# Mamba layer: roots ahead of the weights' loads, and the first 512 rows' convolution moved from the scan into the preparation

**Profiler page.** How to read it: one execution, slowest core, us unless ns; L and a number is a source line. 1 busy time by engine, 2 the same in 40 slices (tenths; PEclk the granted TensorE clock), 3 DMA queues, 4 the chain that set the end, 5 groups by cost and what they waited for, 6 DMA issues and landing times. The chain is left out here.

```text
span 2399.2 us, 65338 instructions; the slowest of 8 cores (2378.4 to 2399.2 us)
## 1 busy us (share of the span) xinstructions
PE 2157.4 (90%) x28051; PEld 1910.7 (80%) x28051; DVE 2166.4 (90%) x3134; ACT 1861.7 (78%) x2608; POOL 378.9 (16%) x407
## 2 busy tenths in 40 slices
PE   4099999999999999999999999965699999969999
PEld 4099999999999999999999999965466666644455
DVE  6899999999999999999999999968699999976266
ACT  5499999999999999999999999845466666643122
POOL 0000000100100010010001001002377777720000
PEclk8599999999999999999999999985699999989999
DMA  8565666565666666666755756013000000039500
GB/s 258 168 195 188 203 199 198 195 209 182 202 193 199 202 199 196 212 191 193 209 191 183 215 179 187 2 49 112 0 1 1 1 1 1 1 121 318 192 3 7
DMA packets 125707, 345.43 MB, mean 144 GB/s; under 512 B 12949, under 2 KB 39829, under 8 KB 124138
## 3 DMA queue, kind: packets, MB, share of 16 engines
q1 hardware_dynamic: 121818, 339.46, 44.7%
q10 hardware_dynamic: 3600, 1.79, 0.5%
HBM read 336.35 MB, written 4.85 MB: 142 GB/s over the span
## 5 line engine op out<-in xcount | busy, mean ns | idle before, releaser
L697 ACT ACTIVATE att_side<-gat_left,gat_right 128x1024 fp8e4<-128x1024 f32 x1320 | 1385.3, 1136 | 35.4 <-DVE att_sel L791 34.5
L811 PE MATMUL att_ps_v<-gat_vals,att_sel 128*128 128x132 f16 x16384 | 1139.5, 221 | 101.1 <-DVE att_sel L791 88.1
L811 PEld LDWEIGHTS att_ps_v<-gat_vals,att_sel 128*128 128x128 fp8e4 x16384 | 1003.8, 97 | 112.1 <-DVE att_sel L791 104.4
L819 PE MATMUL att_ps_v<-gat_vals,gat_mask 128*128 128x132 f16 x8192 | 702.0, 220 | 0.0
L791 DVE TENSOR_TENSOR att_sel<-att_side,gat_mask 128x1024 uint32<-128x1024 uint32 x512 | 628.0, 1230 | 14.4 <-issue 3.3
L819 PEld LDWEIGHTS att_ps_v<-gat_vals,gat_mask 128*128 128x128 fp8e4 x8192 | 538.3, 96 | 0.0
L775 DVE TENSOR_SCALAR att_side<-gat_left,att_neg_right 128x1024 uint8<-128x1024 f32 x728 | 524.6, 754 | 0.0
L150 DVE TENSOR_SCALAR gat_mask<-gat_adjr 128x2048 uint8<-128x2048 f32 (+1 forms) x273 | 317.6, 1164 | 21.3 <-DMA gat_adjr<-in_adj_w_dram 15.1
L141 POOL TENSOR_TENSOR gat_adjr<-gat_adjr,gat_ident 128x128 f32<-128x128 f32 x64 | 58.0, 910 | 1434.5 <-DMA gat_adjr<-in_adj_w_dram 1434.5
L1325 DVE SCALAR_TENSOR_TENSOR scan_cv<-scan_raw,ssm_cw,scan_cv 128x512 f32<-128x512 f32 x144 | 149.2, 1036 | 10.7 <-ACT scan_raw L1243 8.9
L1723 ACT ACTIVATE gnn_th<-gnn_ps_h 128x512 f32<-128x512 f32 (+1 forms) x48 | 28.6, 596 | 96.7 <-PE gnn_ps_h L1928 94.0
(11 more groups left out here) (289 smaller groups left out, 2248.1 us busy)
## 6 DMA issues: line engine op xcount, KB each, us to landing
gat_adjr<-in_adj_w_dram SPq DMA_DIRECT2D x512, 512.0 KB, 4.9
gnn_adjr<-in_adj_own_dram SPq DMA_DIRECT2D x16, 2048.0 KB, 12.3
gat_left<-left_t SPq DMA_DIRECT2D x120, 128.0 KB, 5.8
gat_mask<-in_x_dram SPq DMA_DIRECT2D x4, 1024.0 KB, 12.3
att_d<-att_att SPq DMA_DIRECT2D x8, 512.0 KB, 5.5
rows_xr<-in_x_dram SPq DMA_DIRECT2D x4, 1024.0 KB, 11.9
gnn_w<-in_w_t_dram SPq DMA_DIRECT2D x2, 1364.0 KB
gat_left<-left_t ACTq DMA_DIRECT2D x8, 128.0 KB, 8.3
```

Source lines behind the costliest of these rows:

```text
L697: op = nc.scalar.activation(side[:, step % SIDE_RING, hh, j % ST, :], left[:, run % 2, hh, :], ACT.Sigmoid, bias=right[:, t, h:h + 1], sca ...
L811: nc.tensor.matmul(ps[:, b, hh * HC:(hh + 1) * HC], sel[:, step % SEL_RING, hh, i, b * P:(b + 1) * P].bitcast(F8), vals[:, k * ST + i, pai ...
L819: return nc.tensor.matmul(ps[:, b, 0:COLS].rearrange("p (h x) -> p h x", h=HP)[:, :, HC // 2:HC], masks.place(mask, w * NT + t).squeeze(1) ...
```

**Old kernel.**

| | before |
|---|---|
| time, median of 3 runs | 2397.04 us |
| the profiled execution's own time | 2401.07 us |
| its span, slowest core (core 3) | 2399.2 us |
| spans of the eight cores | 2378.4 to 2399.2 us |
| busy, share of the span: PE / DVE / ACT / POOL | 90% / 90% / 78% / 16% |
| PE clock granted, mean, core 3 | 0.947 |
| Mamba preparation, core 3 | 1609.2 to 1697.4 us |
| first matmul of the scan, core 3 | 1697.71 us |

**Task.**

```python
x = x + _L0_gnn_ref(_layernorm(x), adj, ...)        # ends in tanh(|v|) * v / |v|
x = x + mamba2_block(_layernorm(x)[None], ...)[0]

zxbcdt = x @ W_in
z, xBC, dt = jnp.split(zxbcdt, [D_INNER, D_INNER + CONV_DIM], axis=-1)    # 256, 384, 4
xp = jnp.pad(xBC, ((0, 0), (D_CONV - 1, 0), (0, 0)))
conv = conv_b + sum((xp[:, k:k + L, :] * conv_w[:, k] for k in range(D_CONV)))   # 4 taps
xBC = silu(conv)
xh, Bmat, Cmat = jnp.split(xBC, [D_INNER, D_INNER + D_STATE], axis=-1)
dt = softplus(dt + dt_bias)
A = -jnp.exp(A_log)
# in chunks of 128 rows: decays exp(cumsum(dt * A)), products inside a chunk,
# the state (64 x 256) carried from chunk to chunk
Y = (Y_diag + Y_off + xh * D[:, None]) * silu(z)
out = Y * rsqrt(mean(Y * Y) + EPS) * norm_w @ W_out @ W_lin + b_lin
```

**Change tried.** In the preparation, ScalarE takes the square root and the tanh of the attention's norms first and issues loads after that; six loads stay on its queue, and five that are needed late (`wot`, `wl`, `nw`, `dskip`, `brow`) go to the rows' queue, behind the second quarter. The halving of the convolution's weights comes after the first quarter's sums. The buffers and semaphores of the convolution now live through both blocks. TensorE projects the three groups of the first 512 rows after the turns of blocks 5 to 7, ScalarE takes them out of PSUM there, VectorE convolves them before the softplus and gates them among its steps; the product of the two output weights comes last. In the scan, slot 0's own preparation is now first, and only the groups of the second 512 rows that fall before slot 0 follow it.

```diff
                 def _(sp):
...
+                        if qt == 1:
+                            for to, value in ((wot[:, :], w_out_t), (wl[:, :], w_lin), (nw[:, :], norm_w),
+                                              (dskip[:, :], d_skip.partition_broadcast(P)),
+                                              (brow[:, :], b_lin.partition_broadcast(P))):
+                                sp.dma_start(to, value).then_inc(late_in, 16)
...
                 def _(act):
-                    for to, value in ((wz[:, :], w_zdt), (wx[:, :], w_xbc),
-                                      (cw[:, :, :], conv_w.rearrange("(g p) k -> p g k", p=P)), (cb[:, :], conv_b),
-                                      (dskip[:, :], d_skip.partition_broadcast(P)), (brow[:, :], b_lin.partition_broadcast(P)),
-                                      (dtb[:, :], dt_bias.partition_broadcast(P)), (al[:, :], a_log.partition_broadcast(P)),
-                                      (wot[:, :], w_out_t), (wl[:, :], w_lin), (nw[:, :], norm_w)):
-                        act.dma_start(to, value).then_inc(w_in, 16)
                     nc.scalar.activation(vn[:, :], square[:, :], ACT.Sqrt).then_inc(vn_root, 1)
                     act.wait_ge(vn_ready, 1)
                     nc.scalar.activation(tn[:, :], vn[:, :], ACT.Tanh).then_inc(tn_ready, 1)
+                    for to, value in ((wz[:, :], w_zdt), (wx[:, :], w_xbc),
+                                      (cw[:, :, :], conv_w.rearrange("(g p) k -> p g k", p=P)), (cb[:, :], conv_b),
+                                      (dtb[:, :], dt_bias.partition_broadcast(P)), (al[:, :], a_log.partition_broadcast(P))):
+                        act.dma_start(to, value).then_inc(w_in, 16)
...
+                        if FIRST_GROUP < b <= FIRST_GROUP + G:
+                            if b == FIRST_GROUP + 1:
+                                act.wait_ge(conv_weights, 2)
+                            take_group(act, 0, b - FIRST_GROUP - 1)
                     act.wait_ge(w_in, 16 * WEIGHTS)
                     nc.scalar.activation(al[:, :], al[:, :], ACT.Exp).then_inc(exps, 1)
+                    for g in range(G):
+                        tanh(act, 0, g)
...
                     for qt in range(Q):
                         add_rows(qt)
+                        if qt == 0:
+                            dve.wait_ge(w_in, 16 * WEIGHTS)
+                            nc.vector.tensor_scalar(cw[:, :, :], cw[:, :, :], 0.5, None, ALU.mult).then_inc(conv_weights, 1)
+                            nc.vector.tensor_scalar(cb[:, :], cb[:, :], 0.5, None, ALU.mult).then_inc(conv_weights, 1)
...
-                    dve.wait_ge(w_in, 16 * WEIGHTS)
-                    dve.wait_ge(wc_ps, 2)
-                    for g in range(2):
-                        link(nc.vector.tensor_scalar(wc[:, g, :], ps_w[:, g * C:(g + 1) * C], nw[:, g:g + 1], None,
-                                                     ALU.mult))
-
-                    link(nc.vector.tensor_scalar(cw[:, :, :], cw[:, :, :], 0.5, None, ALU.mult))
-                    link(nc.vector.tensor_scalar(cb[:, :], cb[:, :], 0.5, None, ALU.mult))
+                    dve.wait_ge(sem["cleared"], 2)
+                    for g in range(G):
+                        for step in convolve(dve, 0, g):
+                            step()
...
                     nc.vector.tensor_tensor(a, a, v, ALU.max).then_inc(arg_ready, 1)
+                    silu(dve, 0, 0)
...
                     link(nc.vector.tensor_scalar(al[:, :], al[:, :], -1.0, None, ALU.mult))
+                    silu(dve, 0, 1)
                     dve.wait_ge(exps, 3)
...
+                    silu(dve, 0, 2)
+                    dve.wait_ge(late_in, 16 * LATE)
+                    dve.wait_ge(wc_ps, 2)
+                    for g in range(2):
+                        nc.vector.tensor_scalar(wc[:, g, :], ps_w[:, g * C:(g + 1) * C], nw[:, g:g + 1], None, ALU.mult)
...
                 def _(pe):
                     pe.wait_ge(consts, 5)
-                    pe.wait_ge(w_in, 16 * WEIGHTS)
...
                     turn_rows(0)
+                    pe.wait_ge(w_in, 16 * WEIGHTS)
                     for b in range(NB):
                         if b + 1 < NB:
                             turn_rows(b + 1)
+                        if FIRST_GROUP <= b < FIRST_GROUP + G:
+                            project(pe, 0, b - FIRST_GROUP)
...
 # the scan: ScalarE; VectorE and TensorE likewise
-                    act.wait_ge(sem["cleared"], 2)
+                    prepare(0)
                     for n, g in due(-1, 0):
-                        take_group(n, g)
-                        if n == 0:
-                            tanh(n, g)
-                    prepare(0)
+                        if n > 0:
+                            take_group(act, n, g)
```

More of the change, by code:

```diff
@@ L879, in mamba_layer @@
         decay = k.sb("decay", [P, 3, NT, HM])
+        HALO = TAPS - 1
+        G = 3
+        raw = k.sb("raw", [P, 2, G, HALO + BLK])
+        cv = k.sb("cv", [P, G, BLK])
+        th = k.sb("th", [P, G, BLK])
+        xs = k.sb("xs", [P, 2, 2, BLK])
+        bt = k.sb("bt", [S, 2, BLK])
+        ct = k.sb("ct", [S, 2, BLK])
+        hs = k.sb("hs", [S, 2, DI])
+        ps_r = k.ps("r", [P, BLK])
+        names = ("raw_ps raw_ready conv_done tanh_done xs_ready seg_ps dal_ready exp_done g_ps x_ps "
+                 "gm_ready mx_ready xrow_ready xdt_ready xdec_ready xd_ready yd_ps st_ps hd_ready hs_ready "
+                 "z_ps zt_done zs_ready y_ready square_done yt_ps yt_ready out_ps yo_ready chain_conv "
+                 "off_ready chain_y chain_end cleared rooted var_ready").split()
@@ new lines, in mamba_layer, with first_slot, due, take_group @@
+        sem = {n: k.sem(n) for n in names}
+        AHEAD = 2
+        def first_slot(n, g):
+            return TB * (n - 1) - AHEAD + g
+        def due(slot, lag):
+            every = [(n, g) for n in range(NB) for g in range(G)]
+            if slot < 0:
+                return [v for v in every if first_slot(*v) + lag < 0]
+            return [v for v in every if first_slot(*v) + lag == slot]
+        def take_group(act, n, g):
+            i = n * G + g
+            act.wait_ge(sem["raw_ps"], i + 1)
+            if n >= 1:
+                act.wait_ge(sem["xs_ready"], i - G + 1)
+            nc.scalar.activation(cv[:, g, :], ps_r[:, :], ACT.Identity, bias=cb[:, g:g + 1],
+                                 scale=cw[:, g, HALO:TAPS]).then_inc(sem["raw_ready"], 1)
+            nc.scalar.activation(raw[:, n % 2, g, HALO:], ps_r[:, :],
+                                 ACT.Copy).then_inc(sem["raw_ready"], 1)
+            nc.scalar.activation(raw[:, (n + 1) % 2, g, 0:HALO], ps_r[:, BLK - HALO:],
+                                 ACT.Copy).then_inc(sem["raw_ready"], 1)
@@ new lines, in tanh, with convolve, tap, follow @@
+        def tanh(act, n, g):
+            act.wait_ge(sem["conv_done"], n * G + g + 1)
+            nc.scalar.activation(th[:, g, :], cv[:, g, :], ACT.Tanh).then_inc(sem["tanh_done"], 1)
+        def convolve(dve, n, g):
+            def tap(j):
+                if j == 0:
+                    dve.wait_ge(sem["raw_ready"], 3 * (n * G + g + 1))
+                op = nc.vector.scalar_tensor_tensor(out=cv[:, g, :], in0=raw[:, n % 2, g, j:j + BLK],
+                                                    scalar=cw[:, g, j:j + 1], in1=cv[:, g, :],
+                                                    op0=ALU.mult, op1=ALU.add)
+                op.then_inc(sem["conv_done"] if j == HALO - 1 else sem["chain_conv"], 1)
+            def follow(j):
+                if j > 0:
+                    dve.wait_ge(sem["chain_conv"], (n * G + g) * (HALO - 1) + j)
+                tap(j)
+            return [lambda j=j: follow(j) for j in range(HALO)]
@@ new lines, in silu @@
+        def silu(dve, n, g):
+            u = n % 2
+            dve.wait_ge(sem["tanh_done"], n * G + g + 1)
+            if g < 2:
+                op = nc.vector.scalar_tensor_tensor(out=xs[:, u, g, :], in0=th[:, g, :], scalar=1.0,
+                                                    in1=cv[:, g, :], op0=ALU.add, op1=ALU.mult)
+            else:
+                for i, to in enumerate((bt, ct)):
+                    rows = slice(i * S, (i + 1) * S)
+                    op = nc.vector.scalar_tensor_tensor(out=to[:, u, :], in0=th[rows, g, :], scalar=1.0,
+                                                        in1=cv[rows, g, :], op0=ALU.add, op1=ALU.mult)
+            op.then_inc(sem["xs_ready"], 1)
@@ L881, in mamba_layer, with project @@
+        def project(pe, n, g):
+            i = n * G + g
+            if i >= 1:
+                pe.wait_ge(sem["raw_ready"], 3 * i)
+            nc.tensor.matmul(ps_r[:, :], wx[:, g * P:(g + 1) * P], ut[:, n * BLK:(n + 1) * BLK],
+                             start=True, stop=True).then_inc(sem["raw_ps"], 1)
         with ExitStack() as ctx:
@@ L928, in mamba_layer @@
             sums_ps = s.sem("sums_ps")
```

(61 more changed lines are left out.)

**Effect.** The kernel needs nearly the same time, 0.34% less.

The changed kernel takes 2391.77 us (median of 20 runs, 2384.26 to 2453.17) beside 2399.18 us for the kernel before (20 runs, 2393.02 to 2438.18). In some executions the cores of one die were granted a lower TensorE clock and took longer (0.912 to 0.921 beside 0.948 to 0.952 of the other die in one of them), so the ratio leaves out the executions that this slowed most, and the "mean core span" of the experiments is taken over the cores of those dies on which every core was granted at least 0.943. The ratio is 0.9966, 95% interval 0.9951 to 0.9981: 8.1 us gained, 4.6 to 11.8 by the interval. The prediction said 14 us.

A forecast was written before the change was run, and what follows sets the result against it. VectorE's start was taken as bound by the first quarter's landing, and the scan's start by work in series; 5 - 3.5 + 12.5 = 14 us off 2397 gave 2383 us, 8 times in 10 between 2376 and 2390.

The forecast's parts named there:

- Start of the preparation: Roots ahead of loads: VectorE starts at 1619 to 1621 us, bound by the first quarter's landing, about 5 us gained.
- End of the preparation: Taps, gated products and ScalarE's groups moved before the scan: together 3.5 us lost.
- The taps' own length: VectorE before the softplus: nine taps at 0.78 us each, placed in 7 us of waiting for TensorE.
- The slowing by GpSimd: During GpSimd's bias addition: nine taps with some slowing take 7 to 9 us, costing 0 to 2 us beyond the wait.
- The gated products: Ahead of the step sizes: two cost 0.9 us, the third hides behind the running sums.
- The quarter into which all three groups were put: ScalarE takes three groups of about 1.5 us where it idled 2.6 us: 1.5 us lost.
- Start of the scan: Serial projections, convolutions and gates before the slots shrink from 22.6 to about 10 us: 12.5 us gained.
- The rest: Behind the three stretches: every core runs the same code, so the shift reaches the end unchanged.
- The way to slower: Late loads and ScalarE delay quarters 10 us, contended taps take 1.04 us, TensorE's clock stays low: 2404 us; slower chance 0.02.
- The sum: Whole kernel: 5 - 3.5 + 12.5 = 14 us off 2397, thus 2383 us; faster chance 0.93.

**Why the prediction was right in direction and too large.**

The kernel became faster because the convolution of the first 512 rows left the start of the scan (13.4 us) and the roots no longer stood behind eleven loads (about 2 us). It gained 8.1 us and not 14 because 7.2 us came back at the end of the preparation, where 3.5 were forecast, and because the roots were worth about 2 us and not 5.

The main cause of the larger part: the moved convolution runs into GpSimd's bias addition. VectorE's second tap (a multiply-and-add over 512 columns, nine in all) lasted 4.93 us while GpSimd added the bias to the last quarter of the rows (4.99 us); the other eight took 0.75 us each. With that addition left out the longest tap took 0.75 us, the stage from the last normalization to the softplus fell from 11.1 to 7.3 us, and the mean span of the cores fell from 2378.4 to 2373.7 us (between two sessions, so good to some 3 us); left out of the kernel before, it changed nothing (2385.4 beside 2385.4 us). The Trainium skill, page "SBUF — State Buffer", section "SBUF: two separate sides", says that VectorE and GpSimd share a pair of ports as an exclusive lock, which whoever starts first keeps for the whole instruction: a VectorE operation with two SBUF inputs blocks fully against a GpSimd operation that reads SBUF. The tap has two inputs in SBUF, and by that rule the trace agrees: the first tap started 0.16 us ahead of the addition and took 0.74 us, the second started during it and ended 0.6 us after it, and none of the others is slowed.

Step by step:

- **Start of the preparation, 5 us forecast, 2.1 measured (1.4 and 0.7 in two stages).** Right that ScalarE's eleven loads ahead of the roots held VectorE back on the slowest core and that the first quarter's landing would be the next bound; mis-sized, and twice. The forecast's own figures give less than 5: an issue of the first quarter's rows at 1610.05 and 11.9 us to the landing make 1621.95, 3.3 us ahead of the old start at 1625.26, and between the slowest cores of the two profiles it was 2.9 us (15.9 to 13.0 from the block's start). And the slowest core was no fair sample: its loads took 12.6 us to issue, those of core 0 took 6.1, and six of the eight cores already waited for the DMA last. With the roots moved alone, the mean span of the cores fell by 2.5 us, and the stage up to the first row addition from a mean of 12.6 us to 11.2. A wait read on one core was taken for all, and the distance to the event that comes second was drawn too large.
- **End of the preparation, 3.5 us of cost forecast; 7.2 measured (6.6 and 0.6 in two stages).** This is the step that failed most. The forecast called the 7 us between the normalizations and the softplus a wait for TensorE. They were room for the taps, but only 2.24 us of them were that wait; 3.94 us were one multiplication of 12 columns, held by the same bias addition, and the hold stayed when the multiplication left. The taps' own length was right: without the bias addition nine taps and their wait are 7.3 us, against 7.4 us of that stage in the kernel before. The slowing by GpSimd was put at up to 2 us; it is 3.8 (11.1 less 7.3), since one instruction is held until the addition ends. The gated products cost 0.6 us as against 0.9. The quarter into which all three groups were put cost 1.5 us by forecast, though three times 1.5 us less 2.6 us of idle time make 1.9; the stages there, from the last row addition to the last normalization, became 2.9 us longer, and with the groups spread over three quarters the mean span fell by 2.1 us and the stages there by 2.3.
- **Start of the scan, 12.5 us gained.** Right in size: 13.4 us from the softplus' end to the first state update, 11.1 from the first matmul to the tanh that the forecast used as its mark.
- **The rest.** Nothing after slot 0 changed (403.6 and 403.3 us for 63 slots, some 272 us behind them), as forecast. The way to slower did not come: the five late loads delayed no quarter (35.2 us from first to last row addition, 35.9 before), and TensorE's clock was back at 1.00 some 12 us after the scan's first matmul, where it had been 22 us.
- **The sum.** Forecast 5 - 3.5 + 12.5 = 14 us; by stages 2.1 - 7.2 + 13.4 + 0.3 = 8.6, and by the timed runs 8.1 (ratio 0.9966, 0.9951 to 0.9981). The scan gave 0.9 us more than forecast, which by luck hid a part of the 6.6 us missing in the preparation.

Left open: of the crowded quarter's cost, how much is ScalarE's own added work and how much its wait for TensorE (the two look alike in size, about 1 us each, in the traces of two cores). Also whether GpSimd's addition for the third quarter costs anything. In the changed kernel one normalization beside it lasted 4.3 to 4.6 us on five cores, where the sixteen took 9.5 to 9.8 us, and 3.2 us on three, where they took 8.3; but with the groups spread, three cores with 4.5 us needed only 8.1, and no kernel left that addition out. A kernel that moves the last quarter's addition elsewhere instead of leaving it out was not tried.

**What to carry to other kernels.**

Before work is moved into another engine's wait, look at what already stands in that wait: an instruction whose time is out of all proportion to its size (12 columns, 3.94 us) was here a hold by another engine, free only as long as nothing useful was put there. When a head start is counted from one core's timeline, look at the same wait on the other cores and at the event that comes second; only the distance between the two is gained. With costs of 2 to 5 us in 2400, stage lengths over all cores and the mean span decide where the slowest core's time does not.

**What the runs showed of the hardware.**

- How long a VectorE instruction is held by a GpSimd tensor addition does not go by its size: a tap of 512 columns lasted 4.93 us (0.75 alone), a normalization of 128 columns up to 4.59 us (0.34 alone), a multiplication of 12 columns 3.94 us (0.17 alone). The held instruction shows no idle time: the wait is in the length of its record. That of the 12 columns ends 0.03 us after the addition's, that of the tap 0.6 us. The addition is longer too, by 0.5 us, where it starts 0.6 us before the end of a tap: 4.99 us, beside 4.51 us for the same quarter in the kernel before. The row statistics are not held. In the kernel before, core 3, sixteen of them take 3.19 us as always while the first of these lines runs, and the small sum behind them is held until it ends (timelines of GpSimd and VectorE):

```profile
1648.76 5.35 POOL L959 TENSOR_TENSOR rows_xr<-rows_xr,ssmprep_brow 128x2048 f32<-128x2048 f32 x1 [37.97 <-ACT ssmprep_xn L985]
...
1649.75 3.19 DVE L1030 BATCH_NORM_STATS2 ssmprep_stats<-rows_xr 128x6 f32<-128x128 f32 x16
...
1652.97 1.18 DVE L88 TENSOR_TENSOR ssmprep_mean<-ssmprep_stats 128x16 f32<-128x16 f32 x1
```

- The time to issue the same eleven loads on ScalarE's queue differed twofold between cores of one execution: 6.1 us on core 0 and 12.6 us on core 3.
- TensorE's clock came back sooner in the changed kernel (core 5) than in the kernel before (core 3). It was granted 0.50, the level of 1.2 GHz, in both through the last 25 us ahead of the scan. In the kernel before that lasted over the scan's first 21.3 us, in which TensorE was busy for 13.2; 0.90 was granted in the next 1 us and 1.00 (2.4 GHz) after it. In the changed kernel it lasted over the first 11.2 us, with 9.7 busy; 0.88 was granted in the next 1 us, and then 1.00.
